# A selective scan with 64 channels by 2 state parities on the partitions, two states to an instruction, and B and C replicated by DMA

## The edit

A unit becomes 64 channels by 2 states (one of each parity) on 128 partitions, and holds two such pairs side by side: 1024 columns, 32 units. Two states are scanned by one instruction; the first step of each direction has a step of 1e25, which makes its decay zero. Step is copied twice onto 128 partitions by DMA (step2); du is spread by one f32 matmul for one or two units, and both halves of the instruction read it. The 32 rows of B and C are computed once for each half, written to DRAM, and read back replicated to all partitions, 512 KB to a load. The decay of a unit is two activations. Eight of the 32 input multiplies go to GpSimd, which reads du from a tile that the DMA fills (du2). The three bf16 parts, the mid and low subtractions and their moves are gone. PSUM now has one bank each for du and for y.

```diff
-ROWS = 128 // N
-GROUPS = I // ROWS
-BLOCK = 32
-BLOCKS = I // BLOCK
-TURNS = BLOCK // ROWS
-UNITS = IMAGES * 2 * GROUPS
-PARTS = 3
-WHOLE, DIRECT = 2, 6
-LIGHT = (32, 35, 36, 37, 40, 41, 44, 45, 47, 51, 53, 55, 59, 60)
-X_RING, H_RING = 4, 12
-DVE_PRODUCTS = (UNITS - 2, UNITS - 1)
-def on_dve(until):
-    return sum(1 for n in DVE_PRODUCTS if n < until)
+PAR = 2
+ROWS = 128 // PAR
+SPLIT = I // ROWS
+STATES = N // PAR
+PER = 2
+STEPS = STATES // PER
+RUN = SPLIT * STEPS
+UNITS = IMAGES * 2 * RUN
+COPIES = 4
+X_RING, H_RING = 4, 6
+POOL_INPUTS = tuple(RUN * k + s for k in range(2 * IMAGES) for s in (2, 6))
...
-        self.b, rest = divmod(u, 2 * GROUPS)
-        self.h, s = divmod(rest, GROUPS)
-        self.turn, self.block = divmod(s, BLOCKS)
-        self.group = self.block * TURNS + self.turn
+        self.k, self.s = divmod(u, RUN)
+        self.b, self.h = divmod(self.k, 2)
+        self.j = self.s // SPLIT
+        self.q = (self.s + self.j) % SPLIT
         self.cols = slice(HALF * self.h, HALF * (self.h + 1))
+    def loads(self):
+        return self.s == 0 or self.s % 2 == 1
+    def du_loads(self):
+        return (RUN // 2 + 1) * self.k + 1 + (self.s + 1) // 2
...
-        mid, low = sb("mid", [I, 2, T]), sb("low", [I, 2, T])
-        parts = sb("parts", [PARTS * BLOCK, BLOCKS, 2, T])
-        b_rep = each("b_rep", [128, T])
-        c_rep = each("c_rep", [128, T])
-        x_in = [sb(f"x_in_{r}", [128, HALF]) for r in range(X_RING)]
-        state = [sb(f"state_{r}", [128, HALF]) for r in range(H_RING)]
+        step2 = [sb(f"step2_{k}", [128, SPLIT, HALF]) for k in range(2)]
+        du2 = [sb(f"du2_{k}", [128, HALF]) for k in range(2)]
+        bc_rows = sb("bc_rows", [128, HALF])
+        b_rep = [sb(f"b_rep_{k}", [128, STATES, HALF]) for k in range(2)]
+        c_rep = [sb(f"c_rep_{k}", [128, STATES, HALF]) for k in range(2)]
+        x_in = [sb(f"x_in_{r}", [128, PER, HALF]) for r in range(X_RING)]
+        state = [sb(f"state_{r}", [128, PER, HALF]) for r in range(H_RING)]
...
-        ps_step = [ps(f"ps_step{q}", [128, HALF]) for q in range(2)]
-        ps_du = [ps(f"ps_du{q}", [128, HALF]) for q in range(2)]
-        ps_y = ps("ps_y", [128, T])
+        ps_dec = [ps(f"ps_dec{r}", [128, PER * HALF]) for r in range(2)]
+        ps_u = ps("ps_u", [128, HALF])
+        ps_y = ps("ps_y", [128, HALF])
...
+            def stage_bc(k):
+                sp.wait_ge(bc_done, k + 1)
+                if k >= 2:
+                    for j in range(STEPS):
+                        if k % 2 == 1 or j > 0:
+                            sp.wait_ge(b_loaded[k % 2][j], 16)
+                        sp.wait_ge(c_loaded[k % 2][j], 16)
+                for rows, stage, staged in ((0, b_stage, b_staged), (128 // 2, c_stage, c_staged)):
+                    for half_of in range(2):
+                        sp.dma_start(stage[k % 2, :, half_of, :, :],
+                                     bc_rows[rows:rows + 128 // 2, :]).then_inc(staged[k % 2], 16)
+            def replicated(stage, k, j):
+                rows = stage[k % 2, :, :, :, :].rearrange("a e (c m) t -> (a e c) m t", m=STATES)
+                rows = rows[:, PER * j:PER * (j + 1), :]
+                return rows.unsqueeze(1).broadcast_to((2 * PAR * COPIES, 128 // (2 * PAR * COPIES), PER, HALF))
+            def load_b(k, j):
+                sp.wait_ge(b_staged[k % 2], 32 * (k // 2 + 1))
+                if k >= 2:
+                    until = RUN * (k - 2) + SPLIT * (j + 1)
+                    sp.wait_ge(inputs, until - on_pool(until))
+                    at_least(sp, pool_inputs, on_pool(until))
+                sp.dma_start(b_rep[k % 2][:, PER * j:PER * (j + 1), :], replicated(b_stage, k, j)
+                             ).then_inc(b_loaded[k % 2][j], 16)
+            def load_c(k, j):
+                sp.wait_ge(c_staged[k % 2], 32 * (k // 2 + 1))
+                if k >= 2:
+                    sp.wait_ge(products, RUN * (k - 2) + SPLIT * (j + 1))
+                sp.dma_start(c_rep[k % 2][:, PER * j:PER * (j + 1), :], replicated(c_stage, k, j)
+                             ).then_inc(c_loaded[k % 2][j], 16)
+            def move_step(k):
+                b, h = divmod(k, 2)
+                sp.wait_ge(stops_set, k + 1)
+                if k >= 2:
+                    sp.wait_ge(decays, RUN * (k - 1))
+                for q in range(SPLIT):
+                    for par in range(PAR):
+                        sp.dma_start(step2[k % 2][ROWS * par:ROWS * (par + 1), q, :],
+                                     whole[b][ROWS * q:ROWS * (q + 1), STEP, half(h)]).then_inc(step_moved[k % 2], 16)
+            def move_du(k):
+                b, h = divmod(k, 2)
+                sp.wait_ge(du_done, k + 1)
+                if k >= 2:
+                    sp.wait_ge(pool_inputs, on_pool(RUN * (k - 1)))
+                for par in range(PAR):
+                    sp.dma_start(du2[k % 2][ROWS * par:ROWS * (par + 1), :],
+                                 whole[b][ROWS:, DU, half(h)]).then_inc(du_moved[k % 2], 16)
...
+            stage_bc(0)
+            load_c(0, 0)
+            move_step(0)
+            move_du(0)
+            for j in range(1, STEPS):
+                load_b(0, j)
+                load_c(0, j)
+            stage_bc(1)
+            move_step(1)
+            move_du(1)
+            for k in range(1, 2 * IMAGES):
+                for j in range(STEPS):
+                    load_b(k, j)
+                    load_c(k, j)
+                if k + 1 < 2 * IMAGES:
+                    stage_bc(k + 1)
+                    move_step(k + 1)
+                    move_du(k + 1)
...
+            def spread_step(q):
+                pe.wait_ge(stops_set, 1)
+                pe.wait_ge(*((b_first_done, 2), (bc_done, 1))[q])
+                mm((w0, w1)[q][:, :], select(q), whole[0][:, STEP, half(0)], start=True, stop=True
+                   ).then_inc(step_spread, 1)
+            def spread_du(n):
                 u = Unit(n)
-                if n < 2:
-                    pe.wait_ge(*((step_done, 1), (gate_done, 2 * IMAGES))[n])
-                at_least(pe, scans, n - 1)
-                spread(u, STEP, ps_step[n % 2]).then_inc(step_spread, 1)
-            def spread_du(n):
-                u = Unit(n)
-                at_least(pe, inputs, n - 1)
+                if not u.loads():
+                    return
+                pe.wait_ge(du_done, u.k + 1)
                 if n == 0:
-                    pe.wait_ge(u_done, 1)
-                if n - 3 in LIGHT:
-                    warm(1, ps_du[n % 2])
-                spread(u, DU, ps_du[n % 2]).then_inc(du_spread, 1)
+                    pe.wait_ge(b_first_done, 1)
+                else:
+                    pe.wait_ge(inputs, n - on_pool(n))
+                mm(ps_u[:, :], select(u.q), whole[u.b][:, DU, u.cols], start=True, stop=True).then_inc(du_spread, 1)
...
-                pe.wait_ge(products, n + BLOCKS - on_dve(n + BLOCKS))
-                at_least(pe, dve_products, on_dve(n + BLOCKS))
-                for k in range(BLOCKS):
-                    u = Unit(n + k)
-                    start = START["collect"] + BLOCK * u.turn
-                    last = mm(ps_y[BLOCK * k:BLOCK * (k + 1), half(u.h)], packed[:, start:start + BLOCK],
-                              state[(n + k) % H_RING][:, :], start=False, stop=(u.turn == TURNS - 1),
-                              tile_position=(0, BLOCK * k))
+                pe.wait_ge(products, min(n + SPLIT, UNITS - 1))
+                if n + SPLIT == UNITS:
+                    pe.wait_ge(last_product, 1)
+                for m in range(PER):
+                    for i in range(SPLIT):
+                        u = Unit(n + i)
+                        last = mm(ps_y[ROWS * u.q:ROWS * (u.q + 1), :], w("ident2"), state[(n + i) % H_RING][:, m, :],
+                                  start=False, stop=(u.j == STEPS - 1 and m == PER - 1), tile_position=(0, ROWS * u.q))
...
-                act.wait_ge(step_spread, n + 1)
-                f(ps_step[n % 2][:, :], ps_step[n % 2][:, :], ACT.Exp, scale=a_neg[:, u.group:u.group + 1]
-                  ).then_inc(decays, 1)
+                at_least(act, scans, n - 1)
+                if n < SPLIT:
+                    act.wait_ge(step_spread, n + 1)
+                    taken = (w0, w1)[n][:, :]
+                else:
+                    act.wait_ge(step_moved[u.k % 2], 16 * SPLIT * PAR * (u.k // 2 + 1))
+                    taken = step2[u.k % 2][:, u.q, :]
+                if n < 2:
+                    act.wait_ge(*((step_done, 1), (u_done, 2))[n])
+                for m in range(PER):
+                    at = STATES * u.q + PER * u.j + m
+                    last = f(ps_dec[n % 2][:, HALF * m:HALF * (m + 1)], taken, ACT.Exp, scale=a_neg[:, at:at + 1])
+                last.then_inc(decays, 1)
...
-                pool.wait_ge(c_done, 2 * u.b + u.h + 1)
-                held = state[n % H_RING][:, :]
```

(257 more changed lines are left out.)

221 lines of the change are left out of this document (68 added, 153 removed).

## What the kernel has to compute

```python
dt_r, Bm, Cm = jnp.split(ssm_in, [R, R + N], axis=-1)
dt = jax.nn.softplus(dt_r @ W_dt.T + b_dt)
A = -jnp.exp(A_log)

def step(state, inp):
    dt_t, B_t, C_t, u_t = inp
    dA = jnp.exp(dt_t[:, :, None] * A)
    state = dA * state + dt_t[:, :, None] * B_t[:, None, :] * u_t[:, :, None]
    y = jnp.einsum('bin,bn->bi', state, C_t)
    return (state, y)
```

## Baseline

| | |
|---|---|
| time, median of 3 runs | 175.26 us (174.92 to 177.97) |
| span of the profiled execution, slowest core | 172.8 us |
| VectorE busy | 144.9 us, 84% |
| TensorE busy | 131.2 us, 76% |
| GpSimd busy | 95.2 us, 55% |
| ScalarE busy | 78.0 us, 45% |
| mean granted TensorE clock of that core | 0.881 |
| moved by DMA | 7.95 MB |

### Its profile

The page is one execution under the profiler, slowest core; times in us unless marked ns, Lnnn a source line. Parts: engine busy times, 40 slices in busy tenths (PEclk is TensorE's granted clock), DMA queues, the critical chain, the costliest instruction groups (busy, mean ns, idle before and its releaser), DMA issues.

```text
span 172.8 us, 1977 instructions; the slowest of 8 cores (169.7 to 172.8 us)
## 1 busy us (share of the span) xinstructions
PE 131.2 (76%) x524; PEld 56.5 (33%) x524; DVE 144.9 (84%) x210; ACT 78.0 (45%) x150; POOL 95.2 (55%) x91
## 2 busy tenths in 40 slices
PE   7969799787389766749459679397769759659981
PEld 7847344232132212112114133123215123224661
DVE  2384669999999999999999997987999998999100
ACT  2296984365236545534543434233444434433032
POOL 8210006665395757669569499373767667562000
PEclk9999999999858997896996975858987996996999
DMA  3900005910573000552200555000000000000000
GB/s 54 269 6 0 0 2 127 210 34 0 121 168 75 0 4 2 121 121 62 62 0 1 120 121 125 0 0 0 0 0 0 0 2 4 0 15 0 0 0 15
DMA packets 4985, 7.95 MB, mean 46 GB/s; under 512 B 1392, under 2 KB 1776, under 8 KB 4848
## 3 DMA queue, kind: packets, MB, share of 16 engines
q1 hardware_dynamic: 4976, 7.85, 19.5%
HBM read 1.42 MB, written 0.13 MB: 9 GB/s over the span
## 4 chain that ended last, share of the span: by engine, by line
DVE 38%; PE 38%; issue 11%; ACT 10%; DVEq 1%; ACTq 0%
DVE state L1143 20%; DVE x_in L1135 12%; PE ps_step L472 6%; PE ps_y L514 6%; PE ps_step L369 6%; ACT ps_step L789 3%; PE ps_w L445 3%; PE ps_du L472 3%; DVE mid L1116 2%; PE ps_w L532 2%; PE ps_w L525 1%; DVE soft L1088 1%; PE ps_w L543 1%; DVE whole L1093 1%; PE ps_step L460 1%
## 5 line engine op out<-in xcount | busy, mean ns | idle before, releaser
L946 POOL TENSOR_TENSOR state<-state,c_rep 128x512 f32<-128x512 f32 x62 | 79.1, 1279 | 38.9 <-DVE state L1143 38.8
L1143 DVE TENSOR_TENSOR_SCAN state<-ps_step,x_in 128x512 f32<-128x512 f32 x64 | 77.4, 1210 | 0.1
L789 ACT ACTIVATE ps_step<-ps_step,a_neg 128x512 f32<-128x512 f32 x64 | 42.4, 662 | 71.7 <-PE ps_step L472 66.4
L472 PE MATMUL ps_step<-parts,spread 96*128 96x512 bf16 x58 | 26.5, 457 | 32.9 <-DVE state L1143 32.5
L1135 DVE TENSOR_TENSOR x_in<-ps_du,b_rep 128x512 f32<-128x512 f32 x64 | 42.6, 667 | 3.7 <-PE ps_du L472 3.7
L472 PEld LDWEIGHTS ps_step<-parts,spread 96*128 96x128 bf16 x58 | 5.8, 100 | 72.7 <-DVE state L1143 64.2
L472 PE MATMUL ps_du<-parts,spread 96*128 96x512 bf16 x58 | 25.6, 441 | 0.0
L514 PE MATMUL ps_y<-state,packed 128*32 128x512 f32 x128 | 22.3, 778 | 0.0
L961 POOL TENSOR_TENSOR low<-mid 128x512 f32<-128x512 f32 x8 | 8.1, 1037 | 17.6 <-DVE mid L1116 17.6
L369 PE MATMUL ps_step<-warm_zero 128*128 128x128 f32 x84 | 14.0, 317 | 1.1 <-DVE warm_zero L999 1.1
L369 PEld LDWEIGHTS ps_step<-warm_zero 128*128 128x128 f32 x84 | 13.1, 228 | 3.8 <-DVE state L1143 1.7
(11 more groups left out here) (170 smaller groups left out, 148.9 us busy)
## 6 DMA issues: line engine op xcount, KB each, us to landing
parts<-whole SPq DMA_DIRECT2D x16, 128.0 KB, 2.4
parts<-mid SPq DMA_DIRECT2D x16, 128.0 KB, 2.4
parts<-low SPq DMA_DIRECT2D x16, 128.0 KB, 2.4
packed<-in_packed SPq DMA_DIRECT2D x1, 1067.0 KB, 6.5
packed<-in_packed SPq DMA_DIRECT2D x1, 129.0 KB, 3.3
xa<-in_x_t SPq DMA_DIRECT2D x2, 64.0 KB, 2.9
out<-ofin SPq DMA_DIRECT2D x2, 64.0 KB, 1.7
w_qkv<-in_w_qkv SPq DMA_DIRECT2D x1, 64.0 KB, 2.2
```

The source lines that it names most:

```text
L472: return mm(bank[:, :], spread16[:, u.turn, :], top16(parts[:, u.block, q, u.cols]), start=True, stop=True)
L789: f(ps_step[n % 2][:, :], ps_step[n % 2][:, :], ACT.Exp, scale=a_neg[:, u.group:u.group + 1]).then_inc(decays, 1)
L946: tt(held, held, c_rep[u.b][:, u.cols], ALU.mult).then_inc(products, 1)
L1143: v.tensor_tensor_scan(state[n % H_RING][:, :], ps_step[n % 2][:, :], x_in[n % X_RING][:, :], 0.0, ALU.mult, ALU.add).then_inc(scans, 1)
```

## Expected

VectorE was taken to set the pace between 30 and 158 us. From 175.3 us, 28 us saved and 10 us given back made 157 us; the prediction was 156 us, range 148 to 168 us.

## Measured

The edit cost 11.5% of the run time.

The changed kernel took 195.82 us (median of 4 runs, 195.04 to 198.25) against 175.56 us for the kernel before on the same chip: 1.115 times as long, with a 95% interval of 1.110 to 1.121. It is 20 us slower, where 19 us faster was forecast.

The account below looks back on a forecast made before the run.

Parts of the forecast that it names:

- VectorE is the limit, and about 28 us of its work goes: VectorE, pacing 30 to 158 us, loses about 28 us through wider multiplies, fewer scans, no mid and fewer set-up copies.
- 17.5 to 19.5 were counted: VectorE's loop: 24 multiplies at 1.17 us save 14.5 us; 32 scans fewer save 3 to 5 us.
- 3 us given back at the start, for loads that queue behind a write to DRAM: Start: first 512 KB loads queue behind a DRAM write; 1067 KB had taken 6.5 us to land; costs 3 us.
- 2 us given back at unit 16: Unit 16: GpSimd must finish step times u after twelve double products, then moves and loads follow; costs 2 us.
- 4 us for the coupling of VectorE and GpSimd: Main loop: GpSimd's some 98 us nearly equals VectorE's 102 us; waiting for each other in order costs 4 us.
- A tail of 15 us, and 1 more for the double product and a colder TensorE: Kernel end: the 15 us tail with GpSimd idle stays; double last product and possibly colder TensorE add 1 us.
- The strongest way to slower, 183 us, by all of B and C going through one queue: Loop: 16.8 MB through one queue; at 8.5 us a pair, DMA sets 136 us, total 183; slower given 0.08.

## Review

### Why the prediction was wrong

The forecast was 156 us (its sum gives 157), in a range of 148 to 168, with a chance of 0.85 for faster; the kernel took 195.8 us, 1.115 times as long as before. The main cause is the way by which B and C reach the partitions, and it has two parts, both measured by undoing them in the changed kernel. Each half's B and C rows were written to DRAM by DMAs that had 2 as their outermost dimension and took 13.26 us to land; with 32 outermost, the same bytes and as many DMAs, they landed in 2.37 us and the kernel took 180.1 us instead of 195.8. And the first replicated loads of the later halves were issued behind copies of step and du, which at the third half wait for GpSimd (12.6 us in the queue); with these loads moved ahead as well it took 169.4 us, 0.970 times the kernel before.

Step by step:

- *VectorE is the limit, and about 28 us of its work goes.* The limit of the kernel before was read rightly, but VectorE did not stay the limit: it was busy for 84% of the span before and 65% after. The times of the single instructions came within 6%, but the sum was mis-sized too: busy time fell by 19.2 us, from 144.9 to 125.7. The means of before had been taken times their count, 120 us for 64 multiplies and scans. In the trace of before such instructions overlap: a multiply started 0.58 us and a scan 1.14 us before the next one, 1.71 us a unit, 110 us for 64. After, a unit takes 3.31 us with its own multiply and 2.20 without, 97 us for 24 and 8. That saves 13 us where 17.5 to 19.5 were counted. And two of VectorE's other instructions ran longer beside GpSimd: its step times u by 1.5 us and its last product by 1.0.
- *3 us given back at the start, for loads that queue behind a write to DRAM.* This is the term that failed worst. VectorE stood still for 16.35 and then 1.20 us before unit 2; with the wide writes for 4.75 and 1.20. The price had been read from a load of 1067 KB into SBUF that landed in 6.5 us; the write of half as many bytes took twice as long, at a DMA share of 0.13. The shape of its access pattern stood in the diff.
- *2 us given back at unit 16.* The reason given, that GpSimd must first make step times u and then the moves and loads follow, was what happened, but VectorE waited 4.78 us there. And it was counted at one of three changes of halves: at the second half VectorE waited 8.76 us, as a second write of 12.53 us landed 4 us before that wait ended; with the wide writes this wait was 3.36 us. A further 3.62 us, before unit 13, stood in no term: ScalarE waited for the narrow write to read out the one tile of rows before it could copy the next ones in, and the decays waited behind it. With the wide writes this wait is gone.
- *4 us for the coupling of VectorE and GpSimd.* Not measured by itself; of VectorE's waits between the first and the last scan, one of 1.20 us is put down to GpSimd. With all inputs on VectorE the kernel with the wide writes took 185.5 instead of 180.1 us, so the split helps.
- *A tail of 15 us, and 1 more for the double product and a colder TensorE.* From the end of the last scan to the end of the span it was 14.9 us before and 17.6 after, and 14.6 with the wide writes and the loads moved. The double product costs nothing more (1.29 us in that last kernel, 1.26 for the two of before), but it took 2.27 us in the changed one, where GpSimd was still at work beside it. TensorE did come in colder: after it had waited 2.39 us for GpSimd, its 16 warm-up matmuls, behind which the last sums stand, took 3.05 us (granted clock 0.62 from 177 to 180 us, so partly at 1.2 GHz) where they took 2.05 us at a clock of 1.00 in the kernel with the loads moved.
- *The strongest way to slower, 183 us, by all of B and C going through one queue.* It named the DMA, but by its volume. With all loads halved the changed kernel took 197.8 us, and 183.4 with the wide writes, and the kernel of 169.4 us loads every byte: bytes were not what it waited for, but when each round trip could begin and how wide it ran.

Of the 13 us between 169.4 and the 156 forecast, VectorE's mis-sized sum accounts for 8 (busy time 125.0 us in that kernel, so 19.9 us less than before and not 28). The rest lies in waits such as the one of 6.97 us that is left before unit 2 in that kernel; no run took it apart.

### What to carry to other kernels

When a value goes round through DRAM to be replicated, write down its chain with a landing time for each link, at every place where the chain starts anew: here the instructions ran as forecast, and links of 13 us ate the gain. Look at the outermost dimension of each DMA; a low DMA share (0.13 here) while work waits for the DMA is a sign of one that runs on few engines, and here another order of dimensions mended it. In a queue that issues in order, put what is ready and needed first ahead of what still waits for another engine, and take savings from the distance between starts in the trace, not from mean times count.

### What the runs showed of the hardware

VectorE instructions that read SBUF alone are stretched by a GpSimd instruction beside them, and longer GpSimd instructions stretch them more. In the kernel after:

```profile
98.61 2.36 POOL L975 TENSOR_TENSOR state<-state,c_rep 128x1024 f32<-128x1024 f32 x1
98.92 2.34 DVE L1106 TENSOR_SCALAR soft<-soft 128x512 f32<-128x512 f32 x1
```

The same tensor_scalar took 0.42 us where GpSimd was idle, and 1.14 us at most in the kernel before, whose GpSimd products are half as long. Once, at 60.41 us, it started just as one GpSimd instruction ended and the next began: then it took 0.42 us, and GpSimd's next one 2.56 instead of 2.36. Step times u, with both inputs in SBUF, took 0.69 us with GpSimd idle and 2.19 beside it. VectorE's last product shows the same. In the kernel after GpSimd is at work beside it until 176.94 us; in the one with the wide writes and the loads moved, only for the first 0.2 us:

```profile
175.75 2.27 DVE L1161 TENSOR_TENSOR state<-state,c_rep 128x1024 f32<-128x1024 f32 x1
```

```profile
152.65 1.29 DVE L1171 TENSOR_TENSOR state<-state,c_rep 128x1024 f32<-128x1024 f32 x1
```

The input multiply, which reads du from PSUM and B from SBUF, took 1197 to 1227 ns in all its 24 places. The Trainium skill, "GPSIMD Engine Reference", section "Specifications", has GpSimd share its SBUF interfaces with VectorE, with contention for instructions in a two-port mode or with two SBUF inputs. The trace agrees for step times u and the product, which have two; the tensor_scalar has one, and no trace here tells in which mode it ran.
